# Cross-attention with a feed-forward part: weight sums moved into the setup, two weight chunks a batch

## The chip, the cores and the metric

The kernel runs on one core of a Trainium2 chip. Its time is the device time of one execution in microseconds (us). The engines named here are TensorE (PE; its weight loads PEld), VectorE (DVE), ScalarE (ACT), GpSimd (POOL) and SyncE (SP), which issues most of the DMAs.

## What is computed

The input x has 32 batches of 100 rows of 512; the context has 32 batches of 361 rows of 256, of which the last 16 are a second input with weights of its own.

```python
x = x + xattn(layernorm(x), ctx)
x = x + ffn(layernorm(x))

# xattn: 16 heads of 32; y_main is the first 345 rows of the context, y_dca the last 16
q = ln_head(x @ Wq + bq); k = ln_head(y_main @ Wk + bk); v = y_main @ Wv + bv
k_dca, v_dca = ln_head(y_dca @ Wkd + bkd), y_dca @ Wvd + bvd
out = (attn(q, k, v) + attn(q, k_dca, v_dca)) @ Wo + bo

# ffn: 512 -> 1408 -> 512, every product with quantised rows and ternary weights
scale = 1 / max(mean(abs(w)), 1e-5);  wq = clip(round(w * scale), -1, 1) / scale
out = bitlinear(silu(bitlinear(x, w1)) * bitlinear(x, w2), w3)
```

The weights w1, w2, w3 must be summed in absolute value over all their elements before any of them can be rounded, and all three must be rounded before the feed-forward part.

## The kernel before, in words

Each engine has its own program, written out in order; semaphores join them. There are three stages.

*Setup* (up to some 90 us). Weights are loaded, centred (so that the layer norms need no mean) and split into a high and a low part; a float32 product is then three products of the parts. The second input's keys and values for all batches are computed at once (`project_dca_k`, `project_dca_v`, `turn_dca`, `affine_dca`) and stored to DRAM, from where each batch loads its own. The biases of the two values go through the output weights once: `spread_bias_v` on VectorE adds the two (L1491) and spreads them to `BVX` (L1493), `fold_bias` on TensorE multiplies them by `wof` (L735), `fold_bias` on VectorE adds the product to `Bo` (L1497). `low_w(Wo, ...)` is VectorE's low part of the output weights (L1465).

*32 batches*. `body(b)` is one step of each engine's program. TensorE's step b scores batch b (`scores`, L826), turns and applies the weights of batches b and b-1 (`turn_p` L836, `context` L851), projects keys, values and queries of batches b+1 and b+2 (L699) and the output of batch b-2 (`project_o`). ScalarE's step b does the softmax of batches b-2 and b-1 and copies banks; `copy_pt` (L1222) copies turned weights out of the one bank `PT`, and `turn_p` waits for it before it writes there again. The setup uses the steps -3 to -1 of the same function, with the setup's own calls under `at(b, -1)` and the like. Steps 32 to 34 run the last batch out.

*25 tiles of the feed-forward part* (from some 960 us). `ups` is the product with w1 and w2 in three thirds (L1033), `turn_t` the turn of a tile's quantised rows (L1016), `copy_t` (L1372) its copy to `XQT`. Tile 0 and parts of tile 1 are put between the last batches' steps. On ScalarE, step 33 ends with `copy_ctx` of batch 31 (L1232, waits for `context_d`, the second input's product L869); behind it stand `square_t` of tile 1 (L1366) and the first gates (`swish`, L1393).

The weights for the feed-forward part are worked on beside the batches. They come in 24 halves of 704 columns for the sums. The first six (`EARLY`) are loaded to the places `RAW` that the rounded weights take later, and summed by ScalarE in the setup (`sum_half`, L1110); the other 18 go through `RW`, two in each of the batches 0 to 8 (`SUMS`: the four entries are the places in a batch's step, one for each group of heads). In batch 9 (`WEIGHED`) TensorE adds up the sums over the partitions and VectorE derives the scales. Then come 48 chunks of 352 columns: two in each of the batches 11 to 22 and three in each of the batches 23 to 30 (`TERNARY`). A chunk is rounded by ScalarE (`round_piece`, L1115), clipped by VectorE one place later (`clip_pieces`, L1655) and converted by ScalarE (`ternary_piece`, L1121). SyncE loads halves and chunks at the end of each of its steps. `ups` of tile 0 waits for all 48 (`f_quant`).

Of the kernel before, what the change touches and what calls it, by code (L numbers as in the profile page):

```python
# [59 lines left out]
EARLY = 6  # L60
# [5 lines left out]
def build(nc, x, yT, ydT, wq, wk, wv, wkd, wvd, wo, bq, bk, bv, bkd, bvd, bo,  # L66
# [5 lines left out]
    with ExitStack() as ctx:  # L72
# [93 lines left out]
        bvs = sb("bvs", [P, QC], F32, setup)  # L166
# [209 lines left out]
        WEIGHED = (0, 9)  # L376
        TERNARY = {11 + k: (None, 2 * k, None, 2 * k + 1) for k in range(12)}
        TERNARY.update({23 + k: (None, 24 + 3 * k, 25 + 3 * k, 26 + 3 * k) for k in range(8)})
# [6 lines left out]
        def half_place(h):  # L385

            k = h // 2 % 2 * (HID // 2)
            if h < EARLY:
                return RAW[h // 2][:, h % 2 * (HID // 2):(h % 2 + 1) * (HID // 2)]
            return RW[h % 2][:, k:k + HID // 2]  # L390

        def loads(h):

            return 16 * (EARLY // 2 if h < EARLY else h // 2 + 1)

# [15 lines left out]
        def _(sp):  # L411
# [32 lines left out]
            def load_half(h):  # L444
                m, k = divmod(h, 2)
                n, c = divmod(m, 4)
                if h >= EARLY:
                    sp.wait_ge(f_loaded[h % 2], loads(h) - 16)
                    need(sp, f_abs, h - 3)
                sp.dma_start(half_place(h), raw[n][:, c * HID + k * (HID // 2):c * HID + (k + 1) * (HID // 2)]).then_inc(f_loaded[h % 2], 16)  # L450
# [240 lines left out]
        def _(pe):  # L691
# [190 lines left out]
            def body(b):  # L882
# [12 lines left out]
                if live(prev):  # L895
                    context(prev, 1)
                    turn_p(prev, 3, 0)
                if live(next1):
                    freed((output(prev2), x1_ready, tile_num(out_tile(prev2)) + 1), (live(next1), k_biased, CH * num(next1) + 3))
                    turn_k(next1, 1, A)  # L900
                if live(prev):
# [11 lines left out]
                if live(prev):  # L913
                    turn_p(prev, 3, 2)
                if live(b):
                    scores(b, 1)
                if live(prev):
                    freed((live(next1), kt_full, CH * num(next1) + 2), (output(prev2), x1_ready, tile_num(out_tile(prev2)) + 1), (live(next1), k_biased, CH * num(next1) + 3), (live(b), v_copied, CH * num(b) + 2), (live(prev2), ctx_normed, num(prev2) + 1))
                    turn_d(prev, A)
                    if at(b, 32):  # L920
                        turn_t((0, 0))
# [7 lines left out]
                if live(prev):  # L929
                    context(prev, 3)  # L930
                    if at(b, 32):
                        pe.wait_ge(f_quant, CHUNKS)
                        ups((0, 0), 0)
# [49 lines left out]
                if live(next1):  # L983
                    freed((live(next2), kt_full, CH * num(next2) + 1), (query(next1), qt_full, tile_num(tile(next1)) + 1), (live(next1), kt_full, CH * num(next1) + 3))
                    project_v(next1, 2, A)
                    if at(b, -1):
                        fold_bias()
# [91 lines left out]
            ups((0, 0), 1)  # L1079
# [14 lines left out]
        def _(act):  # L1094
# [29 lines left out]
            def high_w(w, full, s, value, done):  # L1124
                act.wait_ge(s, value)
                act.activation(w[0][:, :, :], full[:, :, :], ACT.Copy).then_inc(done, 1)

# [115 lines left out]
            def body(b):  # L1243
# [24 lines left out]
                if live(b):  # L1268
                    square_k(b, 2)
                if live(prev2):  # L1270
# [13 lines left out]
                if query(b):  # L1284
                    square_q(tile(b))
                    if at(b, 0):
                        affine_dca(0)
                        affine_dca(1)
                if live(prev2):
                    copy_pt(prev2, 3, 0)  # L1290
                if live(prev):
# [7 lines left out]
                if live(b):  # L1299
                    affine_k(b, 1, B)  # L1300
                    if at(b, 0):
                        affine_dca(2)
                        first_dca()
                        affine_dca(3)
                if live(prev2):
                    copy_pt(prev2, 3, 2)
                    copy_d(prev2, B)
                    if at(b, 33):
                        copy_t((0, 0))
# [659 lines left out]
```

## Time and profile before

| | |
|---|---|
| time, median of 3 runs | 1213.49 us (1212.33 to 1213.76) |
| profiled execution: its time, its span | 1213.56 us, 1211.7 us |
| mean granted TensorE clock (1.0 is 2.4 GHz) | 0.983 |
| busy: PE, PEld | 1145.7 us (95%), 822.9 us (68%) |
| busy: DVE, ACT, POOL | 982.4 us (81%), 945.8 us (78%), 745.5 us (62%) |
| chain that ended last, by engine | PE 75%, ACT 15%, issue 4%, DVE 3%, DMA 2%, POOL 2% |

In the rows below times are microseconds from the span's start. A row of a timeline has its start, its length, engine, line, operation, destination <- sources, shape and count; in brackets stands the time that the engine was idle before it and what ended that. Shares of a matrix product's time overlap with its neighbours, so starts are the safer reading. The chain of waits is followed back from the last instruction: each piece is released by the one ahead of it.

### The profile page before, as it was taken

How to read it: one execution, taken by the hardware profiler on the slowest of the kernel's cores; microseconds unless marked ns; L12 is line 12 of the kernel's file. 1: busy time of each engine (PE TensorE's matmuls, PEld its weight loads, DVE VectorE, ACT ScalarE, POOL GpSimd, SP SyncE). 2: the span in 40 equal slices, each digit the busy share in tenths (PEclk: the TensorE clock that was granted, in tenths of full speed). 3: DMA queues.
4: the chain of work that ended last, by engine and by line, in shares of the span. 5: the costliest groups of instructions: out<-in, count | busy, mean ns of one | idle time of the engine just before them, and what ended most of it. 6: DMA issues, size and time to landing. Idle time of an engine off the chain costs nothing.

```text
span 1211.7 us, 28993 instructions
## 1 busy us (share of the span) xinstructions
PE 1145.7 (95%) x10276; PEld 822.9 (68%) x10276; DVE 982.4 (81%) x2065; ACT 945.8 (78%) x2442; POOL 745.5 (62%) x518
## 2 busy tenths in 40 slices
PE   5669999999999999999999999999999799999997
PEld 2346777777777777777777777777776555555554
DVE  6858888778888898888888898889886678888884
ACT  2547887778777888888877888888887668888885
POOL 2577877778677777778777777778774122222221
PEclk9889999999999999999999999999999899999999
DMA  9132112222112111111212122221111101211210
GB/s 292 59 109 58 41 50 58 57 58 69 38 36 52 46 44 46 46 47 38 58 46 49 43 58 52 52 52 44 47 42 40 54 22 53 68 56 52 69 44 35
DMA packets 83165, 69.12 MB, mean 57 GB/s; under 512 B 48472, under 2 KB 62808, under 8 KB 83032
## 3 DMA queue, kind: packets, MB, share of 16 engines
q1 hardware_dynamic: 81976, 66.32, 19.8%
q8 instruction: 80, 1.31, 0.4%
q10 hardware_dynamic: 1056, 1.06, 0.3%
q14 instruction: 53, 0.43, 0.1%
HBM read 51.09 MB, written 16.25 MB: 56 GB/s over the span
## 4 chain that ended last, share of the span: by engine, by line
PE 75%; ACT 15%; issue 4%; DVE 3%; DMA 2%; POOL 2%; SPq 0%; ACTq 0%; POOLq 0%
PE PJ L699 29%; PE PT L836 10%; PE Z L1033 10%; ACT Pb L1208 6%; PE Z L826 5%; PE PJ L1057 5%; PE CTX L851 5%; ACT PTs L1222 3%; PE CTX L869 3%; PE PT L1046 2%; PE PJ L783 2%; ACT KF L1190 1%; DMA W<-w1r 1%; PE PJ L859 1%; PE PJ L748 1%
## 5 line engine op out<-in xcount | busy, mean ns | idle before, releaser
L562 POOL TENSOR_TENSOR kr<-kvar,half 128x16 f32<-128x16 f32 (+1 forms) x96 | 319.1, 3324 | 73.6 <-DVE kvar L1555 66.1
L1208 ACT ACTIVATE Pb<-Z,nmax 100x345 f32<-100x345 f32 x512 | 279.6, 565 | 26.6 <-DVE SD L1583 23.3
L1588 DVE TENSOR_REDUCE nmax<-Z 100x2 f32<-100x690 f32 x256 | 221.2, 868 | 41.0 <-PE Z L826 41.0
L1222 ACT ACTIVATE PTs<-PT 128x400 f32<-128x400 f32 (+1 forms) x384 | 195.2, 508 | 61.6 <-PE PT L836 60.2
L836 PE MATMUL PT<-ident,Pb 100*128 100x100 f32 (+1 forms) x1536 | 205.3, 256 | 18.1 <-ACT PTs L1222 16.4
L836 PEld LDWEIGHTS PT<-ident,Pb 100*128 100x128 f32 (+1 forms) x1536 | 163.5, 147 | 72.8 <-issue 39.0
L1033 PE MATMUL Z<-W,XQT 128*128 128x512 fp8e4 (+1 forms) x600 | 128.6, 364 | 0.2 <-DVE WS L1862 0.2
L1208 ACT ACTIVATION_READ_ACCUMULATOR Pb<-Z,nmax 100x1 f32 x512 | 114.3, 223 | 0.0
L562 POOL TENSOR_TENSOR qr<-qvar,half 125x16 f32<-125x16 f32 x26 | 77.5, 2982 | 41.2 <-DVE qvar L1537 41.2
L1033 PEld LDWEIGHTS Z<-W,XQT 128*128 128x128 bf16 x600 | 58.7, 98 | 58.6 <-issue 3.1
L851 PE MATMUL CTX<-PTs,V 128*32 128x100 f32 (+1 forms) x3072 | 94.3, 256 | 0.0
L559 POOL TENSOR_TENSOR KT1low<-KF,KT1high 128x512 fp32r<-128x512 f32 (+1 forms) x48 | 58.9, 1228 | 53.8 <-DVE KT1high L1570 53.8
L559 POOL TENSOR_TENSOR KT0low<-KF,KT0high 128x512 fp32r<-128x512 f32 (+1 forms) x48 | 58.2, 1212 | 47.1 <-DVE KT0high L1570 47.1
L657 POOL TENSOR_TENSOR fs<-fs,ones_half 128x2 f32<-128x2 f32 (+1 forms) x27 | 18.4, 681 | 106.9 <-DVE fs L1815 106.9
L851 PEld LDWEIGHTS CTX<-PTs,V 128*32 128x32 f32 (+1 forms) x3072 | 65.5, 111 | 23.8 <-issue 18.1
L1548 DVE TENSOR_TENSOR Kb<-PJ,Bk 128x512 f32<-128x512 f32 (+1 forms) x96 | 65.6, 683 | 16.6 <-issue 7.8
L562 POOL TENSOR_TENSOR fs<-fs,half 128x1 f32<-128x1 f32 (+1 forms) x52 | 32.2, 619 | 69.8 <-DVE fs L1838 69.8
L1190 ACT ACTIVATE KF<-PJ,norm 128x512 f32<-128x512 f32 (+1 forms) x96 | 72.3, 754 | 0.3 <-PE PJ L783 0.3
L1057 PE MATMUL PJ<-W,HQT 128*128 128x512 fp8e4 x275 | 68.9, 385 | 0.3 <-ACT HQT L1402 0.3
L1862 DVE SCALAR_TENSOR_TENSOR WS<-Z,fs,SG 128x512 f32<-128x512 f32 (+1 forms) x75 | 52.6, 702 | 19.0 <-ACT SG L1393 18.4
L1177 ACT ACTIVATE Ksq<-Kb 128x512 f32<-128x512 f32 (+1 forms) x96 | 61.0, 636 | 6.8 <-DVE Kb L1548 6.5
L1560 DVE TENSOR_TENSOR Kb<-Kb,kr 128x512 f32<-128x512 f32 (+1 forms) x96 | 65.4, 682 | 0.4 <-POOL kr L562 0.4
(226 smaller groups left out, 3036.4 us busy)
## 6 DMA issues: line engine op xcount, KB each, us to landing
Yf<-yT SPq DMA_DIRECT2D x32, 361.0 KB, 3.5
XC<-x_scratch SPq DMA_DIRECT2D x25, 256.0 KB, 2.7
out<-OUT SPq DMA_DIRECT2D x25, 256.0 KB, 2.0
Xb<-x SPq DMA_DIRECT2D x25, 250.0 KB
x_scratch<-X SPq DMA_DIRECT2D x25, 250.0 KB
VB<-vd_scratch SPq DMA_DIRECT2D x256, 4.0 KB, 1.9
RW<-w2r SPq DMA_DIRECT2D x8, 352.0 KB, 3.5
RW<-w3r SPq DMA_DIRECT2D x8, 352.0 KB, 5.8
```

Of the source, the lines that this page charges most:

```text
L559: pool.tensor_tensor(dst, full, high.bitcast(F32), ALU.subtract).then_inc(ready, 1)
L562: pool.tensor_tensor(dst, src, half[0:rows, 0:n], ALU.pow).then_inc(ready, 1)
L699: mm = pe.matmul(out_, l, r, start=n == 0, stop=n == len(terms) - 1)
L836: mm = pe.transpose(PT[0:ROWS[c], j * S1:j * S1 + S1], Pb[0:S1, g % 2, j, c * P:c * P + ROWS[c]], ident[0:S1, 0:S1])
L851: mm = pe.matmul(CTX[HD * j:HD * j + HD, g * S1:g * S1 + S1], V[b[1] % 2][0:K, c, HD * h:HD * h + HD], PTs[CH * (g % 2) + c][0:K, j * S1:j ...
L1033: mm = pe.matmul(bank_[:, 0:NCOL[n]], XQT[t[1] % 2][:, c * P:c * P + P], W12[w][:, c * HID + NOFF[n]:c * HID + NOFF[n] + NCOL[n]], start=c ...
L1057: mm = pe.matmul(YB[:, :], HQT[:, k * P:k * P + P], W3[:, k * QD:k * QD + QD], start=k == 0, stop=k == HC - 1)
L1190: act.activation(KF[(b[1] + c) % 2][:, :, 0:R], src, ACT.Identity, bias=KB_, scale=KW).then_inc(kt_full, 1)
L1208: act.activation(Pb[0:S1, g % 2, j, :], S[j][0:S1, 0:MAIN], ACT.Exp, bias=nmax[:, h:h + 1], accum_out=rsum[b[1] % 2][:, h:h + 1]).then_inc ...
L1222: act.activation(PTs[CH * (g % 2) + c][0:ROWS[c], :], PT[0:ROWS[c], 0:GROUP * S1], ACT.Copy).then_inc(pt_copied, 1)
L1548: dve.tensor_tensor(Kb[c][0:R, :], bk_[0:R, :], Bk[0:R, :], ALU.add).then_inc(k_biased, 1)
L1588: dve.tensor_reduce(nmax[:, h:h + 2], Z[0:S1, 2 * i:2 * i + 2, 0:MAIN], X, ALU.max, negate=True).then_inc(s_max, 1)
```

## The change

- `EARLY` goes from 6 to 18: twelve more halves are loaded to `RAW` in two further rounds, each as soon as the sum of the half that lay there is done, and summed by ScalarE in step 0, three at a time. Six halves are left for the batches 0 to 2. SyncE issues these loads ahead of its store of the second input's values.
- The scales are derived in batch 3, and two chunks are rounded in each of the batches 5 to 28.
- The value biases are spread by ScalarE (four activations of 128x128, with the one bias as scale and the other as bias of a tile of ones) in place of VectorE; TensorE's product with them moves from the end of step -1 to an earlier place in it. VectorE's fold stays. VectorE's low part of the output weights moves behind the query's norm.
- Two of the second input's four affines on ScalarE, and the copy of its first batch's keys, move behind the copy of x for the next tile.
- At the end of the batches `turn_t` and `copy_t` of tile 0 move forward, its first third of `ups` moves ahead of `turn_d` and `context` of the last group, and its second third moves from behind step 32 to ahead of `context_d`.

```diff
-EARLY = 6
+EARLY = 18
...
         SUMS = {k: (EARLY + 2 * k, None, EARLY + 2 * k + 1, None) for k in range((HALVES - EARLY) // 2)}
-        WEIGHED = (0, 9)
-        TERNARY = {11 + k: (None, 2 * k, None, 2 * k + 1) for k in range(12)}
-        TERNARY.update({23 + k: (None, 24 + 3 * k, 25 + 3 * k, 26 + 3 * k) for k in range(8)})
+        WEIGHED = (0, 3)
+        TERNARY = {5 + k: (None, 2 * k, None, 2 * k + 1) for k in range(CHUNKS // 2)}
...
-                return RAW[h // 2][:, h % 2 * (HID // 2):(h % 2 + 1) * (HID // 2)]
+                return RAW[h // 2 % 3][:, h % 2 * (HID // 2):(h % 2 + 1) * (HID // 2)]
...
-            return 16 * (EARLY // 2 if h < EARLY else h // 2 + 1)
+            return 16 * (3 * (h // 6 + 1) if h < EARLY else h // 2 + 1)
... SyncE, load_half
+                elif h >= 6:
+                    sp.wait_ge(f_abs, h - 5)
... TensorE, body
                     turn_p(prev, 3, 0)
+                    if at(b, 32):
+                        turn_t((0, 0))
...
                     turn_k(next1, 1, A)
+                    if at(b, -1):
+                        fold_bias()
...
                     turn_p(prev, 3, 2)
+                    if at(b, 32):
+                        pe.wait_ge(f_quant, CHUNKS)
+                        ups((0, 0), 0)
...
                     turn_d(prev, A)
-                    if at(b, 32):
-                        turn_t((0, 0))
...
                     context(prev, 3)
                     if at(b, 32):
-                        pe.wait_ge(f_quant, CHUNKS)
-                        ups((0, 0), 0)
+                        ups((0, 0), 1)
...
                     project_v(next1, 2, A)
-                    if at(b, -1):
-                        fold_bias()
...
             steps(pe, body)
-            ups((0, 0), 1)
             turn_t((0, 1))
... ScalarE
+            def spread_bias_v():
+                act.wait_ge(bias_loaded, 16 * 4)
+                act.wait_ge(dk_biased, DT)
+                for c in range(QC):
+                    ins = act.activation(BVX[:, c, :], ones[:, :], ACT.Identity, bias=bvT[:, 0, c:c + 1], scale=bvT[:, 1, c:c + 1])
+                ins.then_inc(bv_ready, 1)
...
                     square_k(b, 2)
+                    if at(b, 0):
+                        spread_bias_v()
+                        for h in range(6, 9):
+                            sum_half(h)
...
                     square_q(tile(b))
                     if at(b, 0):
+                        for h in range(9, 12):
+                            sum_half(h)
                         affine_dca(0)
                         affine_dca(1)
...
                     copy_pt(prev2, 3, 0)
+                    if at(b, 33):
+                        copy_t((0, 0))
...
                     affine_k(b, 1, B)
-                    if at(b, 0):
-                        affine_dca(2)
-                        first_dca()
-                        affine_dca(3)
...
                     copy_d(prev2, B)
-                    if at(b, 33):
-                        copy_t((0, 0))
...
                     high_x(tile(next1), A)
...
+                    if at(b, 0):
+                        affine_dca(2)
+                        first_dca()
+                        affine_dca(3)
+                        for h in range(12, 15):
+                            sum_half(h)
...
                     square_k(next1, 1)
...
+                    if at(b, 0):
+                        for h in range(15, EARLY):
+                            sum_half(h)
... VectorE
-            def spread_bias_v():
...
                     bias_k(next2, 0, B)
...
-                    if at(b, -1):
-                        low_w(Wo, wof, wo_high, o_ready)
...
                     norm_q(tile(next1))
+                    if at(b, -1):
+                        low_w(Wo, wof, wo_high, o_ready)
...
                     high_k(next1, 2)
-                    if at(b, -1):
-                        spread_bias_v()
```

## Rows read from the trace of the kernel before

**Rows 1.** Windows: stretch, length, PE busy (count), clock, DMA share, GB/s.
```profile
165.70:332.06 166.36, 162.29 (x1669) 1.00 0.22 56
443.56:606.09 162.53, 161.56 (x1670) 1.00 0.19 48
717.65:912.06 194.41, 190.08 (x1957) 1.00 0.20 51
443.56:634.55 190.99, 189.94 (x1955) 1.00 0.19 48
```

**Rows 2.** Timeline of ScalarE, batches 5 and 25.
```profile
242.22 0.85 ACT L1110 ACTIVATE RW<-RW 128x704 f32<-128x704 f32 x1
...
793.60 0.55 ACT L1121 ACTIVATE W<-RW 128x352 fp8e4<-128x352 f32 x1
793.99 0.64 ACT L1115 ACTIVATE RW<-RW,wscale 128x352 f32<-128x352 f32 x1
```

**Rows 3.** Timeline of TensorE right behind those.
```profile
243.66 0.54 PE L836 MATMUL PT<-ident,Pb 100*128 100x100 f32 x4 [0.47 <-ACT PTs L1222]
...
795.13 0.54 PE L836 MATMUL PT<-ident,Pb 100*128 100x100 f32 x4 [0.56 <-ACT PTs L1222]
```

**Rows 4.** Chain that ended last, 60 to 92 us: start, length, what.
```profile
71.27 0.66 ACT KF L1190
...
72.39 1.15 DVE Bkd L1493
...
77.71 3.45 PE CTX L735 x8
...
83.37 3.73 POOL kr L562
...
88.94 2.90 PE PJ L699 x6
```

**Rows 5.** Timeline of VectorE in the setup.
```profile
60.16 2.76 DVE L1465 TENSOR_TENSOR Wolow<-wof,Wohigh 128x2048 fp32r<-128x2048 f32 x1
...
81.18 0.69 DVE L1497 TENSOR_TENSOR Bo<-CTX,Bo 128x512 f32<-128x512 f32 x1 [4.07 <-PE CTX L735]
```

**Rows 6.** Chain that ended last, 960 to 986 us.
```profile
969.18 3.22 PE Z L1033 x8
972.40 0.88 PE CTX L869 x8
...
973.70 0.72 ACT Tsq L1366 x2
```

**Rows 7.** Line L1110, setup: durations min/median/max in ns, first and last start.
```profile
L1110 ACT ACTIVATE W<-W x6: 773/774/790, 32.9 to 36.9; 128x704 f32<-128x704 f32 x6
```

**Rows 8.** Timeline of ScalarE in the setup.
```profile
51.70 0.63 ACT L1171 ACTIVATE QF<-Qb 125x512 f32<-125x512 f32 x1 [5.03 <-DVE Qb L1529]
57.84 0.78 ACT L1152 ACTIVATE Yd<-Z,norm 128x512 f32<-128x512 f32 x1 [5.50 <-PE Z L727]
```

**Rows 9.** Timeline of TensorE in the setup.
```profile
54.35 0.76 PE L699 MATMUL PJ<-Wkhigh,Y1high 128*128 128x512 f32 x1 [3.03 <-POOL Y1low L559]
...
67.34 0.74 PE L699 MATMUL PJ<-Wvhigh,Y0high 128*128 128x512 f32 x1 [4.33 <-DVE XNTlow L1520]
```

**Rows 10.** Timeline of GpSimd in the setup.
```profile
77.99 1.15 POOL L559 TENSOR_TENSOR QTlow<-QF,QThigh 128x500 fp32r<-128x500 f32 x1
```

**Rows 11.** Windows, all engines (PE, PEld, DVE, ACT, POOL), then clock, DMA share, GB/s.
```profile
38.00:46.00 8.00, 2.25 (x5) 0.95 (x6) 7.13 (x12) 7.05 (x10) 2.92 (x1) 0.85 0.00 0
88.00:95.00 7.00, 6.07 (x28) 4.56 (x29) 3.86 (x7) 3.29 (x9) 5.32 (x3) 0.52 0.33 67
```

**Rows 12.** Timeline of TensorE at the turn to the feed-forward part.
```profile
973.45 1.89 PE L1033 MATMUL Z<-W,XQT 128*128 128x512 fp8e4 x8
976.57 0.66 PE L1016 MATMUL PT<-ident,TZ 128*128 128x128 f32 x4 [1.23 <-DVE TZ L1854]
```

**Rows 13.** DMA issues: destination <- source, queue, count, KB each, median us to landing.
```profile
W<-w1r SPq DMA_DIRECT2D x6, 352.0 KB, 10.0
```

More of the change, by code:

```diff
@@ L165, in build @@
         bvT = sb("bvT", [P, 2, QC], F32, setup)
-        bvs = sb("bvs", [P, QC], F32, setup)
         wof = sb("wof", [P, QC, QD], F32, setup)
@@ L1335, in body @@
                         copy_dca_v(0)
-                        for h in range(EARLY):
+                        for h in range(6):
                             sum_half(h)
@@ L1488, in norm_dca @@
                 dve.tensor_tensor(heads(DK[t % 2][:, :]), heads(S[t][:, :]), spread(dr[:, t, :], HD), ALU.mult).then_inc(dk_normed, 1)
-            def spread_bias_v():
-                then(dve.tensor_tensor(bvs[:, :], bvT[:, 0, :], bvT[:, 1, :], ALU.add))
-                dve.wait_ge(dk_biased, DT)
-                dve.tensor_copy(BVX, spread(bvs[:, :], P)).then_inc(bv_ready, 1)
             def fold_bias():
```

## The prediction

> **What bounds the kernel now.** I read the busy table first: TensorE is busy 95% of the span, more than any other engine, so time is to be had only where TensorE stands still. I looked for those places with the windows (busy time and length of stretches that I cut at the first score product of a batch), with the idle time that the timeline prints behind an instruction, and with the chain of waits. Three places bear on the change.
>
> *The steady steps.* [rows 1] are stretches that hold the same places of the pattern of five batches. Batches 13 to 18 carry two rounded chunks each and take 162.53 us; batches 3 to 8 carry two sums each and take 166.36 us: 3.83 us more. Batches 13 to 19 take 190.99 us with two chunks, batches 23 to 29 take 194.41 us with three: 3.42 us more. The reason can be seen one level down. Where a batch has two sums, its second one holds ScalarE for 0.85 us in front of a copy of transposed weights; where it has three chunks, two chunk operations stand back to back in that place [rows 2]. Right behind, TensorE waits 0.47 and 0.56 us for that copy [rows 3]. With two chunks a batch one operation stands there.
>
> *The start.* The chain of waits between 71 and 89 us [rows 4] runs: the key's affine (71.27), the spread of the bias on VectorE (72.39, 1.15 us), the batch of products, the bias product on TensorE (77.71, 3.45 us), then, after VectorE's fold, the power on GpSimd (83.37, 3.73 us) and the third batch's first key product (88.94). VectorE stands idle 4.07 us for the bias product [rows 5].
>
> *The turn to the feed-forward part.* There the chain runs along TensorE [rows 6]: first rows of tile 0 (969.18, 3.22 us), the second input's product of the last batch (972.40), then ScalarE's square for tile 1, which follows the copy of that product's bank.
>
> **The change, part by part.** The sum is made against the profiled execution, 1213.56 us (span 1211.7); the median of the runs is 1213.49, 0.07 less.
>
> *Sums out of batches 3 to 8, two chunks from batch 5 to 28.* Six batches lose what [rows 1] show: 166.36 - 162.53 = 3.83 us. Batches 3 and 4 carry nothing and can't be slower than two chunks. Seven batches lose the third chunk: 194.41 - 190.99 = 3.42 us. Batches 0 to 2 keep their two sums. The number of chunk operations on ScalarE and VectorE and of loads stays, so SyncE's queue sees two chunks a batch as in batches 11 to 22. The weighing by the sums moves from batch 9 to 3, as far behind the last sum as before. Bounds: 5.8 us (a fifth of the excess comes from elsewhere) to 7.9 us (batch 30 also loses three chunks). I take 3.8 + 3.4 = 7.2 us gained.
>
> *Twelve sums in the setup.* One costs ScalarE 0.8 us (six begin from 32.9 to 36.9 us, [rows 7]): 9.6 us in all. Halves 6 to 8 and the four operations that spread the bias stand behind the last key's square, in a gap of 5.03 us; halves 9 to 11 stand behind the query's square, in a gap of 5.50 us [rows 8]. Three sums are 2.4 us. The spread isn't in the trace; nearest are a 128x512 affine of 0.66 us [rows 4] as an upper end, four of which make 2.6 us, and nothing as the lower. 2.4 + 2.6 = 5.0 us just fits. These cost nothing. If the cover were gone, they would put up to 5 us on the query's chain. Halves 12 to 17 have less room: they stand between the second input's affines and the key's affine (71.27), 4.8 us of work. That eats what the next part gives.
>
> *The affines of the second input behind the copy of x.* In the chain of before, the copy of x waited for the second input's fourth affine. Now it stands ahead of two of them, and TensorE's wait of 4.33 us for what follows from it, ahead of the value product at 67.34, goes [rows 9]. Next late are VectorE, which now does the output weights' low part (2.76 us, [rows 5]) between that and the key bias that the next transposes need, and then ScalarE with halves 12 to 17. I place the key's affine about where it was (71.3), with -2 to +2 us as ends.
>
> *Bias product.* The spread leaves VectorE, 1.15 us in front of the key's norm. The product itself moves into the wait of 3.03 us in which TensorE stands for the next batch's low part ([rows 9]), and is away from 77.7 us; its 3.45 us overrun that wait by 0.4 us, and by 3.9 at half clock. What TensorE does after it, the second input's turn, waits for VectorE's norm, which covers at least a part. Two limits remain. The first scores need the query's low part, out of GpSimd at 77.99 + 1.15 = 79.1 us [rows 10] instead of the 81.2 us at which the bias product ended. VectorE no longer stands 4.07 us; its fold could begin at 77.1. The power at 83.37 could then start when GpSimd has done the query's low part and one small power, at about 79.9: 3.5 us earlier, and with it the key product at 88.94. From the spread and the parts above I add 1.0. Start in all: 4.5 us gained, ends 2 (sums on the path) and 7.
>
> The ends hold the clock too. After waits, TensorE ran from 88 to 95 us at 0.52 of its clock, busy 6.07 of 7 us [rows 11]; shorter waits there would return up to 3 us, a longer one near 68 us would take as much. The Trainium skill (TensorE: Matmul & The Clock Gate, HAM oscillation — how this bites in real kernels) says that gaps on TensorE throw its clock back to half, paid at each gap. The trace agrees with 0.52. By that rule alone the new wait near 68 us would take 3 us back, and the sum would be 1206.7; by the rows, where a long wait goes as one comes, it stays 1203.7.
>
> *First feed-forward rows and the turn of tile 0.* The turn only changes places with work that TensorE does in order anyway; its quantised tile is there in time. But the second third of the up and gate products (973.45, 1.89 us, [rows 12]) now stands ahead of the second input's product of batch 31. Before, it lay in the shadow of ScalarE and VectorE, and behind it TensorE still waited 1.23 us for tile 1's quantised rows (976.57). Now the product at 972.40 starts 1.9 us later, and queued behind it are the copy of its bank, the square for tile 1, the table load and the gates of tile 0, all on ScalarE in that order. No row says that ScalarE gets anything earlier in return. Cost 1.9 us; ends 0 (something in the chain has slack that I don't see) and 5 (half clock doubles it, or the wait behind it, grown to 3 us, drops the clock for the output products).
>
> Sum: 1213.56 - 3.8 - 3.4 - 4.5 + 1.9 = 1203.8 us; against the median, **1203.7 us**.
>
> **Rivals.** *The start gives nothing* because halves 12 to 17 lie on its path with their 4.8 us: 1213.5 - 7.2 + 1.9 = 1208.2. For it: ScalarE has no gap named above for them. Against: VectorE's 4.07 us and the bias product go, whatever ScalarE does.
>
> *The turn costs nothing and the start runs at full clock*: 1213.5 - 7.2 - 7 + 0.5 = 1199.8. For it: half clock at 88 to 95. Against: the chain of [rows 6].
>
> *The weights don't hold the steps*, and the excess of [rows 1] comes from loads that the change keeps: 1213.5 - 4.5 + 1.9 = 1210.9. Against it: the waits of [rows 3] sit right behind those operations.
>
> *Slower: ScalarE waits in the setup for halves to land.* Each new half reuses a place that a sum frees, and each sum stands in order ahead of the query's and keys' work. The six halves before took 10.0 us from issue to landing [rows 13]. If three of the four groups of three waited some 5 us each, the start would lose 15 us instead of gaining 4.5: 1213.5 - 7.2 + 1.9 + 15 = 1223. It decides from 5.3 us of loss in the start on. Against it: from 38 to 46 us the DMA engines are idle [rows 11], just when halves 6 to 11 come, and they are wanted at 48.
>
> **How the numbers follow.** Forecast (1201 to 1207) 0.60; start gives nothing 0.15; turn free and full clock 0.14; weights don't hold the steps 0.04; slower 0.04; 0.03 for what I don't see. A measurement here tells 0.2% (2.4 us) from no change, so faster means under 1211.1: 0.60 + 0.15 + 0.14 + part of 0.04 and 0.03 = 0.92; same 0.04, slower 0.04. Range 1199.5 to 1209: from the start's upper end with a cheap turn to the second case with 1 us more.
>
> **What would show it.** Batches 3 to 8 and 23 to 29 of the changed kernel last as long as 13 to 19 of this one; the waits of [rows 3] are gone there. The first scores of batch 1 start 4 to 5 us earlier, with no wait of VectorE for the bias product. From the last scores on, the second input's product of batch 31 starts about 2 us later, and TensorE waits some 3 us ahead of tile 1's turn. I am wrong if the batches keep their lengths, if ScalarE stands behind a half's load in the setup, or if the turn to the feed-forward part gets shorter.

## The result, and the profile after

The changed kernel takes 1202.86 us, median of 4 runs (1202.63 to 1205.08), against 1213.62 for the kernel before on the same chip: ratio 0.9912, 95% interval 0.9891 to 0.9933. The forecast was 1203.7 in a range of 1199.5 to 1209. A second set of runs (label `again`) gave 1202.75 and 0.9911 (0.9895 to 0.9926).

The span of the profiled execution went from 1211.7 to 1200.8 us, 10.9 less. Cut at the first score product of a batch, it went here (the difference is after less before):

| stretch (us) | before | after | again | difference | forecast |
|---|---|---|---|---|---|
| setup, up to the scores of batch 1 | 109.54 | 106.14 | 106.28 | -3.4 | -4.5 |
| batches 1, 2 | 56.16 | 56.19 | 56.16 | 0.0 | 0 |
| batches 3 to 8 | 166.36 | 162.32 | 162.31 | -4.0 | -3.8 |
| batches 9 to 22 | 385.59 | 386.10 | 385.86 | +0.5 | 0 |
| batches 23 to 29 | 194.41 | 190.74 | 190.72 | -3.7 | -3.4 |
| batch 30 | 28.05 | 25.49 | 25.48 | -2.6 | 0 |
| scores of batch 31 to tile 1's first rows | 44.19 | 46.12 | 45.97 | +1.9 | +1.9 |
| from there to the end | 227.40 | 227.71 | 227.59 | +0.3 | 0 |

*The steps.* Windows of TensorE in the changed kernel (stretch, length, busy and count, granted clock, DMA share, GB/s): batches 3 to 8, 23 to 29, then two stretches of the start and the one of the turn. A granted clock of 0.50 is called half clock here (1.2 GHz of 2.4).

```profile
162.33:324.65 162.32, 161.44 (x1672) 1.00 0.19 46
710.74:901.48 190.74, 189.74 (x1955) 1.00 0.18 42
66.50:76.70 10.20, 5.55 (x19) 0.50 0.41 154
87.00:95.00 8.00, 8.00 (x50) 0.79 0.35 65
926.97:973.09 46.12, 35.74 (x365) 0.85 0.09 32
```

The first two answer to [rows 1]: both stretches now last as long as those with two chunks did, and TensorE's idle time in batches 3 to 8 (length less busy time) falls from 4.07 to 0.88 us. ScalarE and TensorE of the changed kernel in batch 5, in the place of [rows 2, 3]:

```profile
237.04 0.55 ACT L1122 ACTIVATE W<-RW 128x352 fp8e4<-128x352 f32 x1
237.42 0.52 ACT L1231 ACTIVATE PTs<-PT 89x400 f32<-89x400 f32 x1
```
```profile
237.66 0.33 PE L826 MATMUL Z<-KT1low,QThigh 32*100 32x362 f32 x4
238.09 0.54 PE L836 MATMUL PT<-ident,Pb 100*128 100x100 f32 x4
```

One conversion of 0.55 us stands ahead of the copy where a sum of 0.85 us stood, and the turn at 238.09 has no bracket: the wait of 0.47 us is gone.

*The start.* TensorE's waits in the changed kernel (idle time and what ended it in brackets):

```profile
50.31 3.60 PE L735 MATMUL CTX<-wof,Bkd 128*128 128x512 f32 x8
56.01 1.25 PE L727 MATMUL Z<-ident,DK 128*128 128x128 f32 x8 [0.72 <-DVE DK L1508]
68.49 0.85 PE L783 MATMUL PJ<-ident,Kb 89*128 89x89 f32 x4 [4.82 <-DVE Kb L1563]
72.01 1.09 PE L763 MATMUL PJ<-ident,Qb 125*128 125x125 f32 x4 [2.67 <-ACT KF L1199]
86.57 0.47 PE L699 MATMUL PJ<-Wkhigh,Y0high 128*128 128x512 f32 x1 [2.87 <-POOL Y0low L559]
```

The bias product, at 77.71 in [rows 4], lies at 50.31, and the turn behind it still waits 0.72 us for VectorE, so it costs nothing. The wait of 4.33 us ahead of the value product [rows 9] is gone. In its place there are two others, 4.82 and 2.67 us, and half clock lies over them, from 66.5 to 76.7. The chain of waits says whose they are:

```profile
64.56 3.27 DVE Wolow L1485
67.83 0.61 DVE Kb L1563
...
69.68 1.73 ACT W L1111 x5
71.41 0.55 ACT KF L1199
...
78.84 0.68 DVE Bo L1512
...
81.02 3.73 POOL kr L562
84.75 1.68 POOL Y0low L559
...
86.57 2.53 PE PJ L699 x6
```

Against [rows 4]: the power `kr` moved from 83.37 to 81.02, the key product from 88.94 to 86.57. VectorE's low part of the output weights and then ScalarE's late sums stand on the chain. VectorE's idle time ahead of the fold is not gone either. It waited 4.07 us for the bias product before; now it stands idle for 3.27 us. The profile names no releaser for it, but the third key product, which TensorE runs late behind those waits, ends at 78.14, just ahead:

```profile
78.23 0.69 DVE L1563 TENSOR_TENSOR Kb<-PJ,Bk 89x512 f32<-89x512 f32 x1 [3.27 <-issue]
```

Why the low part takes 3.35 us here and not the 2.76 of [rows 5], GpSimd's timeline beside VectorE's shows:

```profile
64.28 1.40 POOL L559 TENSOR_TENSOR KDTlow<-Yd,KDThigh 128x512 fp32r<-128x512 f32 x1 [0.35 <-ACT KDThigh L1162]
65.64 3.23 POOL L559 TENSOR_TENSOR KT0low<-KF,KT0high 128x512 fp32r<-128x512 f32 x1
```
```profile
64.48 3.35 DVE L1485 TENSOR_TENSOR Wolow<-wof,Wohigh 128x2048 fp32r<-128x2048 f32 x1
```

GpSimd's 128x512 difference was there first (64.28 to 65.68), and VectorE's ends 2.15 us behind it. GpSimd's next one, which begins at 65.64, takes 3.23 us and ends 1.04 behind VectorE's. By these ends the two do not run side by side; the last section has the lengths of each alone.

ScalarE's sums and the spread, and the one wait for a half's load:

```profile
L1111 ACT ACTIVATE W<-W x18: 772/773/837, 32.0 to 70.5; 128x704 f32<-128x704 f32 x18
...
  DMA W<-w1r: 2.4, 1
```
```profile
45.79 1.64 ACT L1134 ACTIVATE Bkd<-ones,bvT 128x128 f32<-128x128 f32 x4
50.86 0.63 ACT L1180 ACTIVATE QF<-Qb 125x512 f32<-125x512 f32 x1 [1.10 <-DVE Qb L1544]
56.78 0.78 ACT L1161 ACTIVATE Yd<-Z,norm 128x512 f32<-128x512 f32 x1 [2.98 <-PE Z L727]
71.32 0.63 ACT L1199 ACTIVATE KF<-PJ,norm 128x356 f32<-128x356 f32 x1
```

Of the gaps of [rows 8], 5.03 and 5.50 us, 1.10 and 2.98 are left: the spread (1.64) and six sums lie in them and delay nothing. Only the very first sum waits for a load.

*The turn to the feed-forward part.* The chain of waits of the changed kernel, which answers to [rows 6], and TensorE's wait at its end:

```profile
958.05 1.83 PE Z L1035 x8
959.88 0.88 PE CTX L869 x8
...
961.19 0.72 ACT Tsq L1386 x2
```
```profile
964.05 1.00 PE L1018 MATMUL PT<-ident,TZ 128*128 128x128 f32 x4 [2.96 <-DVE TZ L1867]
964.94 2.71 PE L1035 MATMUL Z<-W,XQT 128*128 128x384 fp8e4 x8
```

The second third (958.05) now stands on the chain ahead of the second input's product, and the wait of 1.23 us [rows 12] is 2.96. The product itself starts only 0.6 us later, counted from the scores of batch 31 (32.75 for 32.13 us), and not the 2 us that were forecast. The clock hides the rest: the first third took 3.29 us at half clock before and takes 1.89 now, while the last third, behind the wait, takes 2.71 us at half clock and took 1.46.

### The profile page after: what moved, and what is told of

It reads as the page before. It is cut to its first block, busy times and chain, and to the rows that moved or that the text cites. A ratio compares the mean times of both kernels' runs of the same rounds, so it can differ in the third digit from the quotient of the medians.

```text
span 1200.8 us, 28983 instructions
## 1 busy us (share of the span) xinstructions
PE 1141.6 (95%) x10276; PEld 821.3 (68%) x10276; DVE 984.2 (82%) x2063; ACT 948.4 (79%) x2446; POOL 746.3 (62%) x518
## 4 chain that ended last, share of the span: by engine, by line
PE 81%; ACT 10%; issue 3%; DVE 3%; DMA 2%; POOL 1%; SPq 0%; ACTq 0%; DVEq 0%; POOLq 0%
PE PJ L699 31%; PE PT L836 12%; PE Z L1035 9%; PE Z L826 7%; PE CTX L851 6%; PE PJ L1059 5%; ACT Pb L1217 4%; PE CTX L869 3%; PE PJ L783 2%; PE PT L1048 2%; ACT PTs L1231 2%; DMA W<-w1r 1%; PE PJ L748 1%; PE PJ L763 1%; PE PJ L859 1%
## 5 line engine op out<-in xcount | busy, mean ns | idle before, releaser
L559 POOL TENSOR_TENSOR KT0low<-KF,KT0high 128x512 fp32r<-128x512 f32 (+1 forms) x48 | 60.7, 1264 | 46.2 <-DVE KT0high L1585 46.2
```

The source lines that it names most:

```text
L559: pool.tensor_tensor(dst, full, high.bitcast(F32), ALU.subtract).then_inc(ready, 1)
```

## The experiments

All times are medians; the kernel before took 1214.0 to 1214.6 us beside them. In brackets stand the ratio to it and the ratio's 95% interval. "Less" and "more" are against the 1202.75 us of `again`. Kernels ran on several chips, and most of the intervals overlap, so where times are close, the lengths and waits of a stretch decide. Those come from one profiled execution each.

**The steps.** `thin_sums`: the kernel before, most of 18 sums left out.

```diff
-                act.activation(half_place(h), half_place(h), ACT.Abs, accum_out=...)
+                w = half_place(h)
+                if 6 <= h < 24:
+                    w = w[:, 0:8]
+                act.activation(w, w, ACT.Abs, accum_out=...)
```

> The kernel before, with the sums of halves 6 to 23 taken over 8 of their 704 columns only (this leaves out most of the sums of the batches 0 to 8; loads, places and waits stay). Theory (ScalarE's 0.85 us in front of the copy of turned weights hold the batches): batches 3 to 8 take 162.3 to 163 us instead of 166.4, as in the changed kernel, and the wait of 0.47 us is gone; with batches 0 to 2 about 5.5 us in all, 1208.5 against 1214. Rival (the loads of the halves hold the batches): they keep 166 us, time 1213.5 to 1214.5.

1208.2 us, ratio 0.9936 (0.992 to 0.9953). Batches 3 to 8, window as above:

```profile
165.28:326.57 161.29, 160.46 (x1669) 1.00 0.22 57
```

5.1 us shorter than in [rows 1] (also 1 us shorter than was expected), and batches 1 and 2 are 1.7 shorter, at the same DMA share of 0.22. The wait of 0.47 us is gone. The loads don't hold the batches; ScalarE's sums do.

`three_chunks`: the changed kernel with the old table of chunks.

```diff
-        TERNARY = {5 + k: (None, 2 * k, None, 2 * k + 1) for k in range(CHUNKS // 2)}
+        TERNARY = {11 + k: (None, 2 * k, None, 2 * k + 1) for k in range(12)}
+        TERNARY.update({23 + k: (None, 24 + 3 * k, 25 + 3 * k, 26 + 3 * k) for k in range(8)})
```

> The changed kernel with the old table of chunks: two in batches 11 to 22, three in batches 23 to 30. Theory (two chunk operations back to back hold ScalarE in front of a copy): batches 23 to 29 take 194.4 us again instead of 190.7, the whole 1206.6 us. Rival (batches 23 to 29 are faster for another reason, as the earlier end of the sums): 1202.9 us.

1207.0 us (0.9947, 0.9931 to 0.9963): 4.2 more than the changed kernel. Its batches 23 to 29:

```profile
710.10:904.37 194.27, 189.95 (x1955) 1.00 0.20 51
```

3.5 us more than 190.74; batch 30 takes 26.50 against 25.49. The third chunk is the excess. It also splits the 2.6 us of batch 30: 1.0 is the chunk. The other 1.6 goes with a stretch of 3.4 us at half clock, which lies inside batch 30 before (934.4, batch 30 from 912.06 to 940.11) and behind it after (936.9, batch 31 from 926.97).

**The start.** Since executions differ by up to 1 us in when the first weights land, the start is read from TensorE's turn of x on (59.24 in the changed kernel):

| kernel | x's turn to scores of batch 0 | to scores of batch 1 | of it at half clock |
|---|---|---|---|
| before | 20.77 | 49.24 | 10.2 |
| `turn_only`, the program of before here | 22.47 | 50.93 | 18.8 |
| after / again | 20.23 / 20.04 | 46.90 / 46.70 | 13.7 |
| `turn_back` / `three_chunks` / `ups1_back`, the program of after here | 20.06 / 20.05 / 20.03 | 46.62 / 47.83 / 47.83 | 13.7 |
| `bias_back` | 23.74 | 51.08 | 13.7 |
| `affine_back` | 21.38 | 46.58 | 10.2 |
| `thin_late` | 19.08 | 45.12 | 10.2 |
| `low_back` | 18.51 | 43.73 | 6.8 |
| `low_turn_back` | 18.78 | 46.51 | 13.7 |
| `spread_late` | 17.54 | 43.79 | 10.2 |

`low_back` and `low_turn_back` have the same program in this stretch: their 2.8 us at batch 1 are the clock's (6.9 us more at half), while the first scores differ by 0.3. In the five executions of the program of after they differ by 0.2, and batch 1 by 1.2. So the first scores are the safer reading. The program of before was less steady: its two executions differ by 1.7 us in both columns, at 10.2 and 18.8 us of half clock. What the edits of the start gave behind x's turn is therefore known only as 1.4 to 4.3 us; the profiled pair has 2.3.

`bias_back`: spread on VectorE and the bias product at its old place.

```diff
                     turn_k(next1, 1, A)
-                    if at(b, -1):
-                        fold_bias()
...
                     project_v(next1, 2, A)
+                    if at(b, -1):
+                        fold_bias()
... VectorE behind high_k(next1, 2); ScalarE's four activations away
+                    if at(b, -1):
+                        spread_bias_v()
```

> The changed kernel with the bias spread by VectorE and multiplied by TensorE at the old places, all else as changed. Theory (the product's 3.45 us lie between the last value product and the first scores, VectorE's spread of 1.15 us beside a wait): 3.5 us slower than the changed kernel, 1206.4 us, at most 1207.5; first scores of batch 1 3.5 us later. Rival (the start is held by the moved sums and VectorE's low part, the bias product lay beside them): within 1 us of 1202.9.

1210.19 us (0.9961, 0.9946 to 0.9976), 7.4 more, above the 1207.5 that I gave as the most. The product, TensorE, and VectorE's fold behind it:

```profile
80.86 3.60 PE L736 MATMUL CTX<-wof,Bkd 128*128 128x512 f32 x8
```
```profile
84.49 0.69 DVE L1517 TENSOR_TENSOR Bo<-CTX,Bo 128x512 f32<-128x512 f32 x1 [4.09 <-PE CTX L736]
```

The first scores come 3.6 us later behind x's turn: the product's length, as expected. The rest isn't the bias: in this execution the turn to the feed-forward part takes 3.5 us more, at 27.3 us of half clock instead of 13.7 (below). All six runs of this kernel are above 1206, so the clock at the end may fall as a rule where it falls here; what sets that, the runs don't show.

`affine_back`: second input's affines 2 and 3 ahead of the copy of x again.

```diff
                     affine_k(b, 1, B)
+                    if at(b, 0):
+                        affine_dca(2)
+                        first_dca()
+                        affine_dca(3)
... behind high_x(tile(next1), A)
-                        affine_dca(2)
-                        first_dca()
-                        affine_dca(3)
```

> The changed kernel with one edit undone: the second input's affines 2 and 3 and the copy of its first keys stand again ahead of the copy of x. Theory (this edit gave its part of the gain by letting x through 3 us earlier): copy of x at 63.9 instead of 60.6, everything behind it on VectorE 2.5 to 3 us later, first scores at 82.2, time 1205.6. Rival (VectorE and ScalarE were late for other reasons, the edit is worth nothing): first scores at 79.5 to 80, time 1203.

1203.3 us (0.9918, 0.9902 to 0.9935), 0.5 more: my theory fell. TensorE's waits:

```profile
65.36 0.50 PE L699 MATMUL PJ<-Wvhigh,Y0high 128*128 128x512 f32 x1 [3.01 <-DVE XNTlow L1536]
...
70.43 0.85 PE L783 MATMUL PJ<-ident,Kb 89*128 89x89 f32 x4 [3.30 <-DVE Kb L1564]
```

x does come 3 us later, but a wait of 3.01 us ahead of the value product takes 1.5 us off the one behind it (3.30 for 4.82): the time is mostly waited elsewhere. Of these 1.5 us 1.05 go with VectorE's low part, which takes 2.30 us in this kernel and not 3.35 (last section). At the first scores 1.2 us are left, and at batch 1 nothing.

`thin_late`: halves 12 to 17 summed over 8 columns only.

```diff
+                if 12 <= h < 18:
+                    w = w[:, 0:8]
```

> The changed kernel with halves 12 to 17 summed over 8 of their 704 columns only (this leaves out most of those sums; loads and order stay). Six sums then cost ScalarE about 0.2 us instead of 0.77 each. Theory (the last three sums stand on the path to the key's affine): the affine comes 1.7 us earlier, at 69.6, first scores at 77.8, time 1201.1. Rival (VectorE's low part of the output weights and TensorE at half clock set the start): the affine moves, the first scores don't by more than 0.4 us, time 1202.4 to 1202.8.

1202.01 us (0.9905, 0.9888 to 0.9922).

```profile
69.28 0.85 PE L783 MATMUL PJ<-ident,Kb 89*128 89x89 f32 x4 [4.82 <-DVE Kb L1566]
71.06 1.10 PE L763 MATMUL PJ<-ident,Qb 125*128 125x125 f32 x4 [0.92 <-ACT KF L1202]
```

The wait of 2.67 us falls by 1.75, which is what thinning saves in three sums (0.77 us each go down to 0.19); the one of 4.82 stays, though the three sums ahead of it are thinned too. From x's turn on, the first scores come 1.0 to 1.2 us earlier (only 0.35 from the span's start, as x came later). So sums 12 to 14 cost nothing here and 15 to 17 lie on the path. The time is 0.4 to 0.8 us under the rival's and 0.9 over the theory's; it does not tell the two apart.

`low_back`: VectorE's low part at its old place.

```diff
                     bias_k(next2, 0, B)
...
+                    if at(b, -1):
+                        low_w(Wo, wof, wo_high, o_ready)
... behind norm_q(tile(next1))
-                    if at(b, -1):
-                        low_w(Wo, wof, wo_high, o_ready)
```

> The changed kernel with one edit undone: VectorE's low part of the output weights stands again behind the bias of the key's first chunk, where VectorE waits 2.08 us for the copy of x anyway. Theory (VectorE's 3.35 us ahead of the key's bias are what the start lost against the forecast): the low part of x comes about 1.3 us later, the key's bias about 2.0 us earlier, TensorE's wait of 4.82 us shrinks to 2 to 3.5, the first scores start 1.5 us earlier (78.0 instead of 79.5) and the time is 1201.2 against 1202.8. Rival (ScalarE's sums of halves 12 to 17 set the key's affine): the affine stays at 71.3, first scores and time as in the changed kernel, 1202.8.

1200.58 us (0.9892, 0.9872 to 0.9913), 2.2 less than the changed kernel; its slowest run (1201.19) is below the fastest of the ten runs of the changed kernel (1201.31), though on another chip.

```profile
66.25 0.53 PE L783 MATMUL PJ<-ident,Kb 89*128 89x89 f32 x4 [1.54 <-DVE Kb L1563]
71.31 1.09 PE L763 MATMUL PJ<-ident,Qb 125*128 125x125 f32 x4 [4.53 <-ACT KF L1199]
```

The wait of 4.82 us fell to 1.54, and the first scores come 1.5 to 1.7 us earlier, as expected. Now the key's affine is what is late: 4.53 us, behind three sums. That the low part moved is one edit of the change that cost time.

**The turn.** Length from the scores of batch 31 to tile 1's first rows, and how much of it ran at half clock:

| second third | kernel: length at half clock |
|---|---|
| behind step 32 | `ups1_back` 41.5 at 6.8; before 44.2, `thin_sums` 44.2, `low_turn_back` 44.3 at 13.7; `turn_back` 46.7, `spread_late` 46.8 at 23.9 |
| ahead of the second input's product | `three_chunks` 44.7 at 10.2; after 46.1, `again` 46.0 at 13.7; `affine_back` 46.5 at 17.1; `low_back` 46.7, `turn_only` 47.5 at 20.5; `thin_late` 49.3 at 23.9; `bias_back` 49.6 at 27.3 |

At equal half clock the new place costs 1.8 us at 13.7 and 2.5 at 23.9. Along the first line, a us more at half clock costs 0.24 (44.3 to 46.75 over 10.2 us) to 0.4 (41.5 to 44.3 over 6.9).

TensorE's wait ahead of tile 1's turn is freer of the clock: it is 2.95 or 2.96 us in all eight executions of the second line and 1.22 or 1.23 in all six of the first, at any length of half clock. So the place of the second third is worth 1.73 us of waiting.

`turn_back`: turn, copy and both thirds of tile 0 at their old places.

```diff
                     turn_d(prev, A)
+                    if at(b, 32):
+                        turn_t((0, 0))
...
                     context(prev, 3)
                     if at(b, 32):
-                        ups((0, 0), 1)
+                        pe.wait_ge(f_quant, CHUNKS)
+                        ups((0, 0), 0)
...
             steps(pe, body)
+            ups((0, 0), 1)
             turn_t((0, 1))
```

> The changed kernel with the turn of tile 0, its copy and the first two thirds of its rows at their old places. Theory (the second third stands on the path ahead of the second input's product of batch 31): 1.8 us faster than the changed kernel, 1201.1 us; from the first scores of batch 31 to the first rows of tile 1 44.1 us instead of 45.9. Rival (the stretch is set by where the half clock falls, and the order moves only that): the same 1202.9 us, within 0.5.

1201.33 us (0.9893, 0.9877 to 0.9908), 1.4 less, with overlapping intervals. The profiled execution alone would have misled: it is the slowest of the four, with 46.71 us here, since its clock was low from 936.3 to 960.2.

`turn_only`: these edits of the change made in the kernel before (the diff above, turned round).

> The kernel before with the turn's edits alone: turn and copy of tile 0 forward, its first third of the up and gate products ahead of the last group's work, its second third ahead of the second input's product of batch 31. Theory (the second third stands on the path to tile 1's square): from the last scores to tile 1's first rows 1.9 us longer at the same half clock (46.1 instead of 44.2), time 1215.9 against 1214. Rival (the change's turn cost what it did only because the batches before it had ended otherwise): no difference beyond that of the half-clock stretches, 1213 to 1215.

1216.4 us, median of 12 runs, against 1214.17: ratio 1.0012 (1.0001 to 1.0023). So it costs time, 1.5 to 2.2 us by ratio and medians, though the interval nearly reaches 1. Its wait is 2.95 us; its stretch of 47.5 us has 20.5 of half clock and can't be held against the 46.1 that I expected at 13.7.

`ups1_back`: only the second third back.

```diff
                     context(prev, 3)
-                    if at(b, 32):
-                        ups((0, 0), 1)
...
             steps(pe, body)
+            ups((0, 0), 1)
             turn_t((0, 1))
```

> The changed kernel with only the second third of tile 0's up and gate products put back behind step 32 (turn, copy and first third stay forward). Theory (the second third alone, 1.89 us ahead of the second input's product of batch 31, is the turn's cost): TensorE's wait ahead of tile 1's turn falls from 2.96 to about 1.2 us, and from batch 30's scores to tile 1's first rows it takes about 69.8 us at 13.7 us of half clock, as with the whole turn at its old places, instead of 71.5; time 1201.0 to 1201.5. Rival (the earlier turn, copy and first third cost it): wait and time as in the changed kernel, 71.5 and 1202.8.

1200.1 us (0.9891, 0.9875 to 0.9907).

```profile
961.32 0.66 PE L1016 MATMUL PT<-ident,TZ 128*128 128x128 f32 x4 [1.23 <-DVE TZ L1866]
```

The wait is back at 1.23 us, though turn, copy and first third stay forward, and the time is as low as with the whole turn put back, or lower. So the second third alone makes the wait. The 69.8 us that I expected from batch 30's scores on were 67.0, at 6.8 us of half clock instead of 13.7, so that number can't be held against either theory.

**Better than both.** `low_turn_back`: the diffs of `low_back` and `turn_back` together.

> Both undone: VectorE's low part at its old place and the whole turn of tile 0 (turn, copy, first and second third of the up and gate products) at its old places; everything else as changed. Theory (both edits of the change cost time by themselves and do not touch each other): 1202.8 - 1.5 - 1.4 = 1199.9, faster than both kernels. Rival (the half-clock stretch near 940 us falls otherwise and takes back what is gained): 1201 to 1203.

1200.11 us (0.9885, 0.9865 to 0.9906): what was expected, though only 0.5 under `low_back`, with more half clock in the start and less in the turn.

`spread_late`: that, with the last three sums in gaps of ScalarE.

```diff
                 if query(prev):
+                    if at(b, 1):
+                        sum_half(15)
                     affine_q(tile(prev), A)
+                    if at(b, 1):
+                        sum_half(16)
...
                     affine_k(b, 0, A)
+                    if at(b, 1):
+                        sum_half(17)
... behind square_k(next1, 1)
-                    if at(b, 0):
-                        for h in range(15, EARLY):
-                            sum_half(h)
```

> The version with VectorE's low part and the turn of tile 0 at their old places, and besides the sums of halves 15 to 17 taken from in front of the key's last affine and put one each into three gaps of ScalarE behind it (1.19, 1.75 and 1.82 us). Theory (those three sums, 2.3 us, are what TensorE's wait of 4.52 us for the key's affine consists of for the greater part): the affine at 68.4 instead of 70.7, that wait 2.2 us, first scores at 76.4 instead of 78.7, time 1198.0 against 1200.1. Rival (the transposes or VectorE set the affine, as thin sums gave the changed kernel only 0.5 us of first scores): first scores at 78.2 or later, 1199.6 to 1200.1.

1198.46 us (1196.19 to 1200.77), ratio 0.9858 (0.984 to 0.9877).

```profile
69.10 1.10 PE L763 MATMUL PJ<-ident,Qb 125*128 125x125 f32 x4 [2.21 <-ACT KF L1198]
77.44 0.41 PE L826 MATMUL Z<-KT0high,QThigh 32*100 32x362 f32 x4 [0.41 <-issue]
84.10 0.47 PE L699 MATMUL PJ<-Wkhigh,Y0high 128*128 128x512 f32 x1 [2.43 <-POOL Y0low L559]
```

In `low_turn_back` the first of these rows was

```profile
71.41 1.09 PE L763 MATMUL PJ<-ident,Qb 125*128 125x125 f32 x4 [4.52 <-ACT KF L1198]
```

The wait fell from 4.52 to 2.21 us as expected. Of these 2.3 us the first scores got 1.2 (expected 2.3). TensorE stands 0.41 us ahead of them for nothing that the profile shows, and of the stretch at half clock, which ends at 74.7 to 74.8 in both, 5.6 us now lie on its work behind the wait, where 3.4 did. The time is 4.3 us under the changed kernel, with intervals that do not overlap. It is 1.7 us under `low_turn_back` by the medians, where the intervals overlap.

`again`: the changed kernel as it is.

> The changed kernel once more, beside the three that undo one part of it. Theory (each part has its own share: batches 3 to 8 and 23 to 29 give 7.7 us, the start 3.3 us, the turn to the feed-forward part takes 1.8): 1202.9 us, ratio to the kernel before 0.991. Rival (part of the 0.9 us by which the first halves landed earlier in the profiled execution is chance): 1203.8.

1202.75 us; its stage lengths stand in the first table.

## Why the prediction was right, and where it wasn't

The forecast was 9.8 us of gain; the medians give 10.8, the profiled executions 10.9. The terms, one by one:

- *Sums out of batches 3 to 8*, -3.8: measured -4.0. That ScalarE's sums are the cause, `thin_sums` shows with the loads kept; that they act through the copy is read from the wait that went. The rival by which the weights don't hold the steps is out.
- *Two chunks a batch*, -3.4 for batches 23 to 29: measured -3.7, shown by `three_chunks`. Not in the sum were batch 30 (-2.6, of which 1.0 is its third chunk, named only as an upper end, and the rest goes with the clock) and batches 9 to 22 (+0.5 and +0.3). Batches 9 and 10, which now carry chunks and carried none, are only 0.1 us of that; the rest lies in batches 11 to 22, which carry what they did, and stays open.
- *The start*, -4.5: measured -3.4, and 1.1 of that lies ahead of x's turn, 0.9 of it with the first sum, whose half landed that much earlier (32.0 for 32.9 us; 0.5 in the second execution). Behind x's turn this pair of executions has 2.3 to 2.5 us. Right were the fits in the two gaps, the bias product at no cost, the key's affine "about where it was" (71.32 for 71.27, though x came 1.1 us earlier). The step that failed is that the power at 83.37 "could then start when GpSimd has done the query's low part and one small power, at about 79.9: 3.5 us earlier": it started at 81.02, and the first scores of batch 1 came 3.4 us earlier, not the 4 to 5 named as a sign. GpSimd had done the query's low part at 77.85; the small power and this one waited for VectorE, whose fold began at 78.84 and not at 77.1. The prediction named VectorE's low part and halves 12 to 17 as next late and charged them only at the affine. But the low part took 3.35 us there, not 2.76, because it came behind an operation of GpSimd, and it stood ahead of the key's bias; TensorE stood 4.82 and 2.67 us for the two, then ran its products at half clock up to 76.7, and VectorE's fold stands behind the last key product of these. `low_back` takes the first away and gains 2.2 us by the median and 1.5 to 1.7 at the first scores; `spread_late` takes the second away in `low_turn_back`, and gains 1.7 and 1.2.
- *The clock at 68 us.* The forecast let a long wait go as one came. Between the two profiled executions the half-clock time from x's turn to batch 1 grew from 10.2 to 13.7 us (near 68 us from 3.4 to 10.2, near 88 from 6.8 down to 3.4). But `turn_only`, which has the program of before in this stretch, had 10.2 us of it from 66.3 on and 18.8 in all. So it is not shown that the change made it longer. By the rule that the prediction weighed (the Trainium skill, TensorE: Matmul & The Clock Gate, HAM oscillation — how this bites in real kernels) waits on TensorE are paid with such stretches; the stretches near 66 us agree, before and after, but not with a fixed price.
- *The turn*, +1.9: measured +1.8 to +1.9 at equal half clock, and a wait of 2.96 us where 3 was said, in every execution with the second third at its new place. `ups1_back` shows that it is the second third alone. That the second input's product starts about 2 us later failed as a sign: it was 0.6, for the clock fell on other products.
- *Slower rival*: its waits for loads didn't come; ScalarE waited for one load only, the first.

So the steps and the turn were right by their mechanism, and the start was sized too high. That the sum came within 1.1 us is partly luck: a start that gave 1 to 2 us less was met by a batch 30 that gave 2.6 more, 1.6 of it with the clock.

## What to carry to other kernels

Where a profile shows what the same pattern costs with and without an operation, the difference of the two stretches is a good forecast: here both came within 0.3 us. When a wait is removed, take the next late engine's work from its row and follow it to the matrix engine, instead of letting new work "eat" the gain: the 3.35-us low part and three sums of 0.77 us were on the path within 5 us of the place that was cleared. Work put in order ahead of a product which another engine awaits can cost nearly its whole length, also when it has to be done anyway: here 1.73 us for products of 1.89. And compare stretches at equal half clock, in more than one execution, before a difference of 1 or 2 us is given to an edit.

## What the runs showed of the hardware

- At the ends of the batches, the clock changes more than most edits do. The same program before took 1210.7 us at a mean granted clock of 0.986 and 1215.6 at 0.979. Between kernels with the same program in the stretch of the turn, the half-clock time went from 10.2 to 27.3 us, and with it the stretch from 44.7 to 49.6. What decides which of these an execution gets, no run here shows. The Trainium skill (TensorE: Matmul & The Clock Gate, What's actually happening) says of the ramp to full clock at a kernel's start that it varies from run to run and costs less than 1% of a typical span. The page speaks of the start alone; here a stretch at the other end of the span varies as well, and the 4.9 us of before are 0.4%.
- VectorE's low part of the same 128x2048 tile took 2.30, 2.76 or 3.35 us by its place. 2.30 is `affine_back`, where GpSimd's 128x512 difference was done before it and only a 128x16 power lies beside it:

```profile
65.72 1.20 POOL L559 TENSOR_TENSOR KT0low<-KF,KT0high 128x512 fp32r<-128x512 f32 x1 [0.78 <-DVE KT0high L1586]
67.03 3.28 POOL L562 TENSOR_TENSOR kr<-kvar,half 128x16 f32<-128x16 f32 x1
```
```profile
67.47 2.30 DVE L1486 TENSOR_TENSOR Wolow<-wof,Wohigh 128x2048 fp32r<-128x2048 f32 x1
```

  In the changed kernel the sum 1.05 + 2.30 is its 3.35, where 1.05 is what was left of GpSimd's difference at 64.48 if that took 1.25 (an estimate; 1.26 to 1.28 is what other such differences took), and GpSimd's next difference takes 3.23 us instead of 1.20. The Trainium skill (SBUF — State Buffer, SBUF: two separate sides) has a rule for it: VectorE, in an operation with two inputs from SBUF, and GpSimd, where it reads SBUF, have one pair of ports between them, held for a whole instruction by the one that starts first, while the other waits. The differences agree with it. The power at 67.03 does not: it was there first and lasted 3.28 us, and the low part beside it still took 2.30. The kernel before had the price of such an operation without a difference of GpSimd beside it, in the low part of the query's weights:

```profile
40.05 2.29 DVE L1465 TENSOR_TENSOR Wqlow<-wqf,Wqhigh 128x2048 fp32r<-128x2048 f32 x1 [0.66 <-ACT Wqhigh L1126]
```

  That plus the rest of GpSimd's operation would have been the price to forecast, and not the 2.76 of one place.
- A shorter wait need not bring the clock back: `spread_late` halves TensorE's wait at 69.10 and keeps 6.8 us at half clock there (from 67.9 on), as `low_turn_back` has with 4.52 us.
- Four activations of 128x128 with both scale and bias from a tile took 1.64 us together, where a forecast from the 128x512 affine had an upper end of 2.6.
